# Experts in pairs: the half-row matmuls of two experts side by side, six rotating PSUM banks, and the far sums as halvings on POOL

## What was changed

- The experts go in pairs (a, a+1). TensorE computes the full rows of a, the half rows of a, the half rows of a+1 and the full rows of a+1, and then the second layer of a and of a+1.
- The PSUM tensors `R` (4 banks) and `EO` (2 banks) become one of 6 banks. The first layers of a pair take three banks each, and the two pairs of a group take them in turn; the second layers write banks that are free by then.
- The slots of the next group lie between the second layers of a and a+1 of the second pair. ScalarE and VectorE follow the new order: hidden values of both experts first, then both first-layer weight splits among the additions, then the slot images, then the second-layer weight splits. `eot` has 4 buffers instead of 2.
- The second layer waits for the hidden values bank by bank.
- The sums over slots of the experts 8 to 31 are no longer four VectorE reductions, but repeated additions of halves on POOL; POOL also does the low part of the second expert's `w2` at the start.

```diff
@@ -128,10 +129,11 @@
         probT = cwT
-        R = ctx.enter_context(nc.psum_tensor("R", [P, 4, 512], F32))
-        EO = ctx.enter_context(nc.psum_tensor("EO", [P, 2, 512], F32))
+        R = ctx.enter_context(nc.psum_tensor("R", [P, 6, 512], F32))
+        EO = R[:, 4:6, :]
         Y = ctx.enter_context(nc.psum_tensor("Y", [P, 2, 512], F32))
         G = 3
+        SLOT_BANKS = (0, 1, 2, 5)
...
-            bank = (R[:, G, :], R[:, 2, :], Y[:, 0, :], Y[:, 1, :])[q] if first else R[:, (G, 0, 1, 2)[q], :]
+            bank = (R[:, G, :], R[:, 2, :], Y[:, 0, :], Y[:, 1, :])[q] if first else R[:, SLOT_BANKS[q], :]
             return bank.rearrange("p (b n) -> p n b", b=4)
+        def f1_bank_of(u, second, k):
+            return R[:, 3 * (u ^ second) + k, :]
+        def f2_bank_of(u, second, r):
+            return R[:, ((0, 1), (2, 0))[second][r] if u == 0 else 3 + r, :]
...
                         at = S * i + SB * r
-                        sp.dma_start(eog[at:at + SB, :, :], eot[:, r, :]).then_inc(eo_in[i], 16)
+                        sp.dma_start(eog[at:at + SB, :, :], eot[:, 2 * (i % 2) + r, :]).then_inc(eo_in[i], 16)
...
                 nc.gpsimd.tensor_tensor(w1l[:, e, :], raw[:, e, 0:W1], w1h[:, e, :].bitcast(F32),
                                         ALU.subtract).then_inc(w1_lo, 1)
-            def w2_first(_):
-                pool.wait_ge(w2_hi, 1)
-                nc.gpsimd.tensor_tensor(w2s[:, 0, :, D:2 * D], raw[:, 0, W1:W1 + W2].rearrange("p (t d) -> p t d", t=HT),
-                                        w2s[:, 0, :, 0:D].bitcast(F32), ALU.subtract).then_inc(w2_lo, 1)
+            def w2_first(e):
+                pool.wait_ge(w2_hi, e + 1)
+                nc.gpsimd.tensor_tensor(w2s[:, e, :, D:2 * D], raw[:, e, W1:W1 + W2].rearrange("p (t d) -> p t d", t=HT),
+                                        w2s[:, e, :, 0:D].bitcast(F32), ALU.subtract).then_inc(w2_lo, 1)
+            halvings = [0]
+            def sums_rest(t):
+                wait(pool, rest_sum, t)
+                x = pe_exp[:, t, 2 * GC:].rearrange("p (e s) -> p e s", s=S)
+                width = S
+                while width > 1:
+                    width //= 2
+                    to = tree[:, :, 0:width] if width > 1 else sE[:, t, 2 * EG:E].unsqueeze(2)
+                    y = nc.gpsimd.tensor_tensor(to, x[:, :, 0:width], x[:, :, width:2 * width], ALU.add)
+                    x = tree
+                    if width > 1:
+                        halvings[0] += 1
+                        y.then_inc(tree_up, 1)
+                        pool.wait_ge(tree_up, halvings[0])
+                y.then_inc(rest_sum, 1)
...
                     pool.wait_ge(sl_mm, 4)
                     for t in range(NT):
                         weights(dwn, 1, t, rE).then_inc(dwn_up, 1)
+                    w2_first(1)
+                    for t in range(NT):
+                        sums_rest(t)
                     pool.wait_ge(gate_up, 1)
...
                   (logits_rest, (53.8,)), (expert_max, (39.6, 48.3, 48.8, 54.8,)),
                   (slots_hi_first, (52.5, 55.1,)), (gelu_table, (56.5,)),
                   (lambda _: w1_split(0, 0, 0, 0), (32.9,)), (lambda _: w1_split(1, 1, 1, 0), (34.4,)),
...
+                  (lambda e: w2_split(e, e, e, 0), (18.4, 43.0,)))
             def body(j, first, last):
...
+                for u in range(2):
+                    a, i = j * EG + 2 * u, 2 * u
+                    more = not (last and u == 1)
+                    grp, nxt = j + u, (2 * u + 2) % EG
+                    def low_copy(second, r):
+                        e = a + second
                         act.wait_ge(f2_bank, e * 2 + (r + 1))
                         wait(act, eo_add, e * 2 + (r - 1))
...
+                        nc.scalar.activation(eol[:, r, :], f2_bank_of(u, second, r)[:, D:2 * D],
+                                             ACT.Copy).then_inc(eo_cp, 1)
+                    gelu(a, 0, i, j)
+                    gelu(a + 1, 1, i + 1, j)
+                    if more:
+                        w1_split(a + 2, 0, nxt, grp)
+                    low_copy(0, 0)
+                    if more:
+                        w1_split(a + 3, 1, nxt + 1, grp)
+                    low_copy(0, 1)
+                    if u == 1 and not last:
+                        slots_hi(j + 1)
+                    if first and u == 1:
+                        act.wait_ge(gT_mm, 1)
+                        nc.scalar.activation(gateT[:, :], Y[0:E, 0, :], ACT.Copy).then_inc(gT_up, 1)
+                    if u == (1 if first else 0):
+                        act.wait_ge(cwT_mm, j + 1)
+                        wait(act, comb, j)
+                        nc.scalar.activation(cwT[:, :], Y[:, 1, :] if first else R[:, G, :], ACT.Copy).then_inc(cwT_up, 1)
+                    if more:
+                        w2_split(a + 2, 0, nxt, grp)
+                    low_copy(1, 0)
+                    low_copy(1, 1)
+                    if more:
+                        w2_split(a + 3, 1, nxt + 1, grp)
...
                 link(nc.vector.tensor_tensor(uE[:, :, :], sE[:, :, :], tE[:, :, :], ALU.mult))
                 link(nc.vector.tensor_reduce(uS[:, :], uE[:, :, :], AX.X, ALU.add))
...
-            h_split(0, 0)
-            dve.wait_ge(w1_lo, 2)
-            dve.wait_ge(w2_lo, 1)
...
+                for u in range(2):
+                    a, i = j * EG + 2 * u, 2 * u
+                    more = not (last and u == 1)
+                    grp, nxt = j + u, (2 * u + 2) % EG
+                    def add_low(second, r):
+                        e = a + second
+                        dve.wait_ge(eo_cp, e * 2 + (r + 1))
+                        if u == 1:
+                            dve.wait_ge(eo_in[second], j * EO_IN + EO_IN)
+                        elif not first:
+                            dve.wait_ge(eo_in[2 + second], j * EO_IN)
+                        nc.vector.tensor_tensor(eot[:, 2 * second + r, :], f2_bank_of(u, second, r)[:, 0:D], eol[:, r, :],
+                                                ALU.add).then_inc(eo_add, 1)
+                    h_split(a, 0)
+                    if first and u == 1:
+                        gates(0)
+                    h_split(a + 1, 1)
+                    if first and u == 0:
+                        dve.wait_ge(w1_lo, 2)
+                        dve.wait_ge(w2_lo, 2)
                     if more:
...
+                        w1_split(a + 2, 0, nxt, grp)
+                    add_low(0, 0)
+                    if more:
+                        w1_split(a + 3, 1, nxt + 1, grp)
+                    add_low(0, 1)
+                    if u == 1 and not last:
+                        slots_lo(j + 1)
+                    if more:
+                        w2_split(a + 2, 0, nxt, grp)
+                    add_low(1, 0)
+                    add_low(1, 1)
+                    if more:
+                        w2_split(a + 3, 1, nxt + 1, grp)
...
             def slots(jj):
-                wait(pe, cwT_up, jj if not isinstance(jj, int) or jj > 1 else 0)
+                pe.wait_ge(gelu_bank, jj * 12)
                 for part in range(2):
                     cols = slice(P * part, P * part + P)
-                    if part == 0:
-                        wait(pe, gelu_bank, jj * 12 - 2)
-                    else:
-                        wait(pe, gelu_bank, jj * 12)
                     for t in range(NT):
                         if part == 0:
                             pe.wait_ge(dwn_up, jj * NT + (t + 1))
                         for par in range(2):
                             rows = slice(L * par, L * par + L)
-                            x = mm(R[:, (G, 0, 1, 2)[2 * part + par], GC * t:GC * t + GC], xnp[rows, t, cols],
+                            x = mm(R[:, SLOT_BANKS[2 * part + par], GC * t:GC * t + GC], xnp[rows, t, cols],
                                    dwn[rows, t, :], start=True, stop=True)
...
                   (t2, (26.8, 35.8, 38.8, 44.8,)), (phi_T, (24.5, 28.8,)), (logits, (33.4, 39.4, 42.0, 47.7,)),
                   (slots_first, (50.2, 50.2, 50.2, 51.9,)))
...
+            def f1_pair(a, j, u):
+                c_products = ((w1h, xCh), (w1h, xCl), (w1l, xCh))
+                a_products = ((w1h, xABh), (w1h, xABl), (w1l, xABh))
+                def tile_of(second, t):
+                    return f1_bank_of(u, second, t // 2)[:, (t % 2) * ROWS:(t % 2) * ROWS + ROWS]
+                def full_rows(second):
+                    slot = 2 * u + second
+                    for t in range(HT):
+                        c = slice(P * t, P * t + P)
+                        for p, (w, x) in enumerate(a_products):
+                            y = mm(tile_of(second, t), w[:, second, c], x[:, slot, :],
+                                   start=(not second and p == 0 and t % 2 == 0), stop=(second == 1 and p == 2),
+                                   skip_group_check=True)
+                        if second and t % 2:
```

(147 more changed lines are left out.)

## The computation

```
h = tokens(x) @ W.T + b                      # 8 images x 64 tokens x 192
h = h + attention(layernorm(h))              # one head of 192, softmax over 64 keys
xn = l2norm(layernorm(h)); phin = scale * l2norm(phi)          # E = 32 experts, S = 32 slots
logits = xn . phin                                             # tokens x (E*S)
d_w = softmax(logits, over the S slots of each expert)
c_w = softmax(logits, over all E*S slots)
slots = einsum('bld,bles->besd', xn, d_w)                      # 256 rows of 192 for each expert
hid = gelu(slots @ w1[e] + b1[e])                              # 192 -> 768
eo  = hid @ w2[e] + b2[e]                                      # 768 -> 192
out = h + einsum('bkd,blk->bld', eo, c_w)
```

## Where the time went without the edit

| | us |
|---|---|
| median of 3 runs | 336.45 (335.34 to 337.36) |
| the profiled execution's own time | 334.71 |
| its span in the trace | 332.9 |
| busy in the span: TensorE, weight loads, VectorE, ScalarE, POOL | 308.6, 283.6, 250.7, 224.4, 49.2 |
| busy in 138 to 171 us, a steady group: TensorE, VectorE, ScalarE, POOL | 32.36, 26.81, 24.71, 4.34 |
| busy in 72 to 105 us, most of the first group: TensorE, VectorE, ScalarE, POOL | 29.10, 27.21, 21.86, 6.56 |
| VectorE's four sums over 24 experts (`sums_rest`), each | 0.948 |
| POOL's subtraction of 128 x 1152 elements, each | 2.444 |

### Its profile

How to read it: one execution, slowest core, us unless ns; L and a number is a source line. 1 busy time by engine, 2 the same in 40 slices (tenths; PEclk the granted TensorE clock), 3 DMA queues, 4 the chain that set the end, 5 groups by cost and what they waited for, 6 DMA issues and landing times.

```text
span 332.9 us, 7566 instructions
## 1 busy us (share of the span) xinstructions
PE 308.6 (93%) x2604; PEld 283.6 (85%) x2604; DVE 250.7 (75%) x430; ACT 224.4 (67%) x485; POOL 49.2 (15%) x85
## 2 busy tenths in 40 slices
PE   8898777899599999999999999999999999999993
PEld 8787546799498989898999898989898989898991
DVE  1447988799966788778878887888788878886741
ACT  1299535877375877687767876787678668876830
POOL 1161611000141310031003100310031003000000
PEclk9999989999899999999999999999999999999996
DMA  7990000025244554545454545454554455455112
GB/s 204 406 395 8 2 0 0 2 77 191 89 160 152 168 178 157 169 162 178 154 177 154 177 154 178 162 170 154 178 166 166 159 174 173 157 166 178 26 26 71
DMA packets 20414, 48.41 MB, mean 145 GB/s; under 512 B 2381, under 2 KB 11245, under 8 KB 20398
## 3 DMA queue, kind: packets, MB, share of 16 engines
q1 hardware_dynamic: 20398, 48.21, 43.7%
HBM read 41.51 MB, written 0.39 MB: 126 GB/s over the span
## 4 chain that ended last, share of the span: by engine, by line
PE 70%; DVE 16%; ACT 4%; DMA 4%; issue 3%; SPq 1%; POOL 0%; DVEq 0%; ACTq 0%
PE R L960 20%; PE EO L973 19%; PE R L953 11%; PE EO L974 8%; PE Y L987 4%; DMA phT<-phi_dram 3%; DVE xCl L560 3%; PE R L908 2%; DVE pe_exp L623 2%; DVE hl L544 2%; DVE mE L622 1%; ACT hf L385 1%; DVE xABl L560 1%; DVE sE L654 1%; ACT xABh L397 1%
## 5 line engine op out<-in xcount | busy, mean ns | idle before, releaser
L973 PE MATMUL EO<-w2s,hh 128*128 128x384 f32 x384 | 114.3, 362 | 0.0
L974 PE MATMUL EO<-w2s,hl 128*128 128x192 f32 x384 | 96.1, 250 | 0.0
L385 ACT ACTIVATE hf<-R,raw 128x256 f32<-128x256 f32 x192 | 73.6, 479 | 32.0 <-PE R L960 31.8
L973 PEld LDWEIGHTS EO<-w2s,hh 128*128 128x128 f32 x384 | 72.2, 188 | 2.8 <-issue 1.9
L974 PEld LDWEIGHTS EO<-w2s,hl 128*128 128x128 f32 x384 | 73.4, 191 | 0.0
L544 DVE TENSOR_TENSOR hl<-hf,hh 128x512 fp32r<-128x512 f32 x96 | 63.6, 690 | 3.9
L960 PE MATMUL R<-xABh,w1h 128*128 128x256 f32 x192 | 58.1, 303 | 0.0
L960 PE MATMUL R<-xABl,w1h 128*128 128x256 f32 x192 | 54.6, 284 | 0.0
L960 PE MATMUL R<-xABh,w1l 128*128 128x256 f32 x192 | 54.6, 284 | 0.0
L526 DVE TENSOR_TENSOR w1l<-raw,w1h 128x1152 fp32r<-128x1152 f32 x30 | 40.8, 1361 | 12.0 <-ACT w1h L367 12.0
L496 ACT ACTIVATE eol<-EO 128x192 f32<-128x192 f32 x64 | 21.8, 340 | 34.6 <-PE EO L974 34.6
(11 more groups left out here) (188 smaller groups left out, 432.7 us busy)
## 6 DMA issues: line engine op xcount, KB each, us to landing
raw<-wts_dram SPq DMA_DIRECT2D x32, 579.0 KB, 4.8
raw<-wts_dram SPq DMA_DIRECT2D x32, 576.0 KB, 3.9
eog<-eot SPq DMA_DIRECT2D x64, 96.0 KB, 2.8
pe_exp<-xT_dram SPq DMA_DIRECT2D x4, 384.0 KB, 8.1
phT<-phi_dram SPq DMA_DIRECT2D x1, 768.0 KB, 9.7
eog<-wtokT_dram SPq DMA_DIRECT2D x1, 576.0 KB, 4.8
wat<-wattnA_dram SPq DMA_DIRECT2D x1, 385.5 KB
out_dram<-xn SPq DMA_DIRECT2D x2, 192.0 KB, 2.0
```

The source lines that it names most:

```text
L385: g = nc.scalar.activation(hf[:, at:at + ROWS], R[:, k, m * ROWS:(m + 1) * ROWS], ACT.Gelu, bias=raw[:, slot, W1 + W2 + t:W1 + W2 + t + 1])
L973: mm(EO[:, r, 0:2 * D], hh[:, par, t, rows], w2s[:, par, t, :], start=(t == 0), stop=False)
L974: x = mm(EO[:, r, 0:D], hl[:, par, t, rows], w2s[:, par, t, 0:D], start=False, stop=(t == HT - 1))
```

## Forecast, written ahead of the run

TensorE was taken to set the pace in the expert part, busy 32.36 of 33.0 us per steady group. 336.45 - 5.4 (passages) - 3 (first group) + 0.7 (new waits) gave about 328.5 us, range 323 to 335.

## Measured

Run time went down by 4.6%.

| | us |
|---|---|
| median, changed kernel, 4 runs | 324.38 (320.99 to 327.29) |
| median, kernel before, 4 runs | 336.9 (335.34 to 340.14) |
| ratio | 0.954, 95% interval 0.941 to 0.967 |
| the profiled execution's own time, its span | 327.29, 325.5 |
| a second set of runs of the changed kernel, beside the experiments: ratio | 0.966, 95% interval 0.958 to 0.974 |

The ratios leave out three slower executions of the changed kernel (327.29 and 326.12 us of the first four, 328.39 us of the second four), among them both profiled ones. With all executions the medians have the ratios 0.963 (324.38 to 336.9) and 0.968 (325.69 to 336.33). The traces are therefore compared from the first slot images on.

The account below looks back on a forecast made before the run.

Parts of the forecast that it names:

- fewer passages: TensorE, expert part: going into and out of half rows, some 0.34 us, paid 16 times instead of 32; 5.4 us less.
- the steady groups' wait for the slot images: TensorE's first layer, steady groups: images ready about 0.5 us after TensorE wants them, so almost no gain.
- the first group: First four experts: shorter wait for slot images, with the four long sums off VectorE; about 3 us gained.
- four sums of 0.95 us leave VectorE: First group: the four long sums, 0.95 us each, leave VectorE, part of the case for about 3 us gained.
- the halvings: Sums on POOL: should take 10 to 12 us, with over 15 us before the gates want them.
- The rival, a chain of pairs that waits 0.7 us in each: Expert pairs: each of 16 waits 0.7 us more for VectorE or ScalarE, adding 11 us, 339 us; slower given 0.08.
- New waits: Second layer: new waits for hidden splits, banks or additions, 0.5 to 1 us in all.

## Afterwards

### Why the prediction had the direction right and the size too small

The prediction was 328.5 us (323 to 335), from 336.45; measured were 324.38 us against 336.9. By these medians the gain is 12.5 us where about 8 were forecast; by the ratio, 0.954 (0.941 to 0.967) where 0.976 was forecast, it is about twice as large. A second set of runs gave 0.966 (0.958 to 0.974). The traces, from the first slot images on, give 12.4 us. (The forecast's terms add up to 328.75, which was written as about 328.5.)

**The main cause of the gain** is that TensorE, which sets the pace, needs 1.40 us less for every steady group of four experts (32.95 to 31.55 us from combining to combining), 8.4 of the 12.4 us. It has two parts of like size: two passages less into and out of the half-row matmuls (0.72 us, measured by putting them back), and the wait for the slot images, which is gone (0.64 us of idle time; from start to start 0.72, as the matmuls stood 0.90 us apart where 0.18 is usual).

**Right: fewer passages.** The forecast took 0.34 us for each passage into and out of the half rows, 16 of them, 5.4 us. With two passages for each pair instead of one, and all else alike, the period rose from 31.55 to 32.27 us, 0.36 us each, with TensorE never idle in either kernel's steady groups. What the period's 1.40 us leave beside the wait is 0.34 to 0.38 us each. So 16 passages are 5.8 us, between 5.4 and 6.1. (The reading of 0.34 took 0.12 us for each of eleven steps; one of them, behind the second layer, is 0.09 without a passage, which makes 0.37.) The cost shows in the weight load. Inside a run of matmuls of one shape a load starts about 0.12 us ahead of its matmul; at the passage it starts with it. Weight loads of the kernel before:

```profile
173.32 0.19 PEld L974 LDWEIGHTS EO<-w2s,hl 128*128 128x128 f32 x1
173.68 0.19 PEld L953 LDWEIGHTS R<-xCh,w1h 64*128 64x128 f32 x2 [0.16 <-issue]
173.78 0.19 PEld L953 LDWEIGHTS R<-xCl,w1h 64*128 64x128 f32 x2
...
174.61 0.20 PEld L953 LDWEIGHTS R<-xCh,w1l 64*128 64x128 f32 x2
174.94 0.19 PEld L960 LDWEIGHTS R<-xABh,w1h 128*128 128x128 f32 x1
```

The load that opens the half rows starts at 173.68, as the first half-row matmul itself does, and the one that opens the full rows at 174.94, again with its matmul; 0.36 and 0.33 us lie between loads there, against 0.10 to 0.12 inside the half rows. The Trainium skill, TensorEngine Tiling (Array Packing), section Tiling Modes, says that a change of tiling mode drains TensorE. The trace agrees in that the load no longer runs ahead there, and gives the price here: about 0.36 us for in and out. It does not show a drain by itself.

**Wrong: the steady groups' wait for the slot images.** The forecast said that the images would still come 0.5 us late, so that steady groups would gain almost nothing beyond the passages. They come 0.2 us early: 5.26 us after the slot matmuls start, where TensorE asks for them 5.48 us after. This term was put at about nothing and measures 6 x 0.64 = 3.8 us of idle time, 4.1 us as what the six periods gain beside the passages (6 x 0.68); it is the step that failed. The count came out 0.7 us too late, in a place where 0.5 us decides whether a wait vanishes wholly or nearly not at all. Its working is not on record. But adding single durations end to end gives an error of that size: two weight splits, two additions and four image subtractions are 2 x 1.36 + 2 x 0.35 + 4 x 0.69 = 6.18 us so, and took 5.54 us in the trace (185.90 to 191.44), as neighbours overlap.

The lead does it, not a lighter VectorE. Measured from the start of the slot matmuls, the kernel before had the images after 4.35 us and wanted them after 3.86; the changed kernel has them later, after 5.26, but wants them after 5.48. With the slots one second-layer part later they were ready after 4.34 and wanted after 3.78, and a wait of 0.45 to 0.55 us came back in each group. That kernel also waited 1.4 us in each steady group for the addition that empties a bank, took 33.90 us for a group and ended at 340.48 us, slower than the kernel before (ratio 1.014, 1.009 to 1.018).

**Right in size by luck, wrong in reason: the first group.** The forecast gave it 3 us beside the passages. From the first slot images to the first combining it took 48.03 us before (without the 1.71 us of second layer that then stood ahead of the combining) and 44.28 after, 3.75 us less, of which about 0.7 are passages. Some 1.5 us are a term that the forecast lacked: behind its 3.90 us wait the kernel before ran its next first layer at a mean granted clock of 0.59, and in the changed kernel the clock did not fall there. With the waits, 5.3 us before and 3.0 after, that is 4.5 us, 0.8 more than was gained; where those went is open. And the reason given, that four sums of 0.95 us leave VectorE, does not hold. With the sums back on VectorE the kernel took 323.25 us, ratio 0.962 (0.957 to 0.966), and its first group was 0.4 us shorter, not longer. On POOL the halvings take 18.6 us (65.7 to 84.3), and VectorE's own operations beside them are slower: hidden subtractions 917 ns on average instead of 728, casts 676 instead of 522. The forecast had 10 to 12 us for the halvings, and nothing for this. They ended just ahead of VectorE's first use of them at 84.8 us. What helps the first group is the order: of the kernel before's waits there, the one of 3.9 us came from two sums and the gates standing on VectorE directly ahead of the slot images, while the pair order has its hidden splits, weight splits and additions around them with a second-layer part more of lead. That last point is argued from the traces and was not tried by itself.

**The rival, a chain of pairs that waits 0.7 us in each, did not come.** TensorE was busy 33.00 of 33.00 us in the steady stretches. The margin is thin, though: 0.2 us for the images, and moving the slots by one second-layer part turned the gain into a loss.

**New waits** were put at 0.5 to 1 us in all. In the first group four of 3.0 us together replaced two of 5.3 us. The steady groups had none in the first trace, and in a second one of 0.44 us, once, for a transfer.

What remains open is the whole-kernel size to better than a per cent: the traces give 12.4 us from the first slot images on, the medians 12.5 and 10.6 us, and the ratios of the two sets of runs 4.6% and 3.4% of 336 us, 15.5 and 11.5 us, with intervals that overlap.

### What to carry to other kernels

Where TensorE sets the pace, look at the distance of starts at each change of matmul shape as well as at idle time: a passage into half rows and back cost about 0.36 us here without showing as idle, and putting like shapes side by side halves the number of passages. Place a short independent block of matmuls where the next ones would wait for a bank, and as early as its results' users allow; count both waits that it covers. Before moving work from VectorE to POOL, count what POOL's operations do to VectorE's own time: here the move of 5 us gave nothing. And look at VectorE operations that start beside a long one on POOL: a few tenths of a microsecond in their order cost one execution 2.4 us, as told below.

### What the runs showed of the hardware that was not expected

- VectorE slows beside POOL. In the changed kernel single hidden subtractions took up to 1.40 us against 0.69 while POOL ran, and the cast up to 1.03 against 0.42. Timeline of VectorE there:

```profile
69.56 0.45 DVE L580 CAST hh<-hf 128x512 fp32r<-128x512 f32 x1
70.05 1.40 DVE L583 TENSOR_TENSOR hl<-hf,hh 128x512 fp32r<-128x512 f32 x1
71.37 0.82 DVE L580 CAST hh<-hf 128x512 fp32r<-128x512 f32 x1
```

The Trainium skill, SBUF — State Buffer, section SBUF: two separate sides, says that one port pair is locked for a whole instruction between POOL and a VectorE operation with two SBUF inputs or in a two-port mode. The trace agrees in that both kinds, the subtraction of two SBUF tensors and the cast, grow, while VectorE's addition with one input in PSUM stays at 0.34 us beside POOL (74.88 and 76.96 us). The front part, told last, has one operation that is held for the whole of POOL's. No run here separates the port from other causes.

- The halvings cost more than their elements. Four of 384 elements took 1330 ns on average, and the last ones, of 24 elements, still 721 ns. Both averages hold one slow instance, beside VectorE's weight splits (2.00 and 1.22 us); the others took 1.02 to 1.20 and about 0.55 us (groups of POOL, changed kernel):

```profile
L323 POOL TENSOR_TENSOR tree<-pe_exp 128x384 f32<-128x384 f32 x4 | 5.3, 1330 | 0.2
...
L323 POOL TENSOR_TENSOR sE<-tree 128x24 f32<-128x24 f32 x4 | 2.9, 721 | 0.3
```

- The front part has two lengths, and the order of two operations decides it. In the traces of the changed kernel (twice) and of the one with the sums on VectorE the first layer started at 60.7 to 61.4 us, in the other three at 56.1 to 57.5 us. They part at 20 us. VectorE's small scaling of 128 x 8 elements and POOL's subtraction for `w2` become ready almost together. Kernel before, where VectorE starts first:

```profile
19.98 0.23 DVE L687 TENSOR_SCALAR phs<-pinv,scl 128x8 f32<-128x8 f32 x1 [1.76 <-POOL pinv L273]
20.09 2.62 POOL L300 TENSOR_TENSOR w2s<-raw,w2s 128x1152 fp32r<-128x1152 f32 x1
```

Changed kernel, where POOL does:

```profile
20.12 2.62 POOL L310 TENSOR_TENSOR w2s<-raw,w2s 128x1152 fp32r<-128x1152 f32 x1
20.19 2.58 DVE L722 TENSOR_SCALAR phs<-pinv,scl 128x8 f32<-128x8 f32 x1 [1.76 <-POOL pinv L283]
```

The same 0.23 us operation now ends with POOL's. All six traces divide so: where VectorE started 0.11 to 0.12 us first it took 0.23 us, and where it started 0.07 us behind, 2.58 us. TensorE then waits 2.6 to 2.9 us, until about 25 us, and the mean granted clock from 26 to 30 us is 0.50 to 0.57, where in the other three it is 1.00. From 22 to 24 us, inside the wait, it is still 1.00. So the lower clock follows the wait and does not cause it. The code of this part is the same in all five traces of the changed order, three with the long and two with the short front part; what decides the order in an execution is open. The difference is 3 to 5 us, nearly as much as all saved passages.
